# Decoding table products on the column halves of TensorE, and a sixth down tile decoded by products

## The chip, the cores and the metric

One Trainium2 chip, all eight cores, each with its own program instance and inputs. Two neighbouring cores share one of four sequences of 512 tokens; each computes the outputs of 256 of them. No core talks to another. The metric is the device time of the slowest core in microseconds (us), the median over runs.

## The reference, cut to what matters

The reference adds a Mamba-like state-space block and then a feed-forward block whose weights are entries of a table of 16 numbers.

```
x = x + ssm(ctx, layernorm(x))          # conv, 16 states, scan over 512 tokens, gate silu(z)
gate = einsum('bsh,oh->bso', ln(x), lut[gate_idx])   # o = 1376, h = 512
up   = einsum('bsh,oh->bso', ln(x), lut[up_idx])
x = x + einsum('bsh,oh->bso', silu(gate) * up, lut[down_idx])
```

All in float32. The indices (int32, 1376 x 512 twice and 512 x 1376) are inputs, so every core has to turn them into weights itself.

## The kernel before, in words

Everything is written by hand with semaphores: one instruction stream per engine, in program order, and no scheduler.

**Weights.** A table value is split into a high and a low float16 part. The 1376 rows of gate and of up are cut in 11 tiles of 128 (the last of 96): tile j has one half tile of gate and one of up. `NH` = 22 such half tiles and `JD` of the 11 down tiles are decoded *by planes* (one *step* each, `NS` = 27 steps); the other `TREE` = 6 down tiles are decoded by selection in the end stage.

**A step** (`s`): SyncE loads 1024 (768) columns of indices (`load_idx`), ScalarE makes 2^index of them (`cast`, L417), VectorE makes four planes of bits, two bytes per element, each byte read as an fp8 number (`planes`, L639). TensorE multiplies them with a table of weights (`decode`, L861). The 128 partitions hold 64 input rows twice: the upper ones ask for one half of the table, the lower ones for the other. In the kernel before, the 128 columns of weights give 64 rows of high parts and, below, the same 64 rows of low parts. A *unit* is one PSUM bank of 512 columns: 8 matmuls (4 planes x 2 bytes), two units a step. ScalarE copies each bank into `w_gu` (L405) or, half by half, into `wd_hi` and `wd_lo` (L409, L410). Three banks rotate; TensorE starts unit k when unit k - 3 was copied.

**Stages.** Up to 31 us: projections, convolution, the first steps. From 31 to 166 us: 16 states (`DS`). For each, VectorE scans four tiles (L705) over decays that ScalarE makes with exp (L426), TensorE turns the own tokens around (`turn`, L933, 8 transposes), ScalarE weighs them (L443), GpSimd makes the next state's input (L323) and adds to the sums by DMA. Between the scans the engines do steps: `SCAN_STEPS` deals them out, one or two to each state but the last. The order in ScalarE's stream is: fourth decay of a state, the copies and casts left from the state before, three decays ahead, weighing, the copies and cast of this state's first step if it has two.

Then GpSimd merges the two sums (L355, L358), VectorE builds the residual, its norm and `xn` (L793 to L814), TensorE turns `xn`, ScalarE and VectorE split it into `xt_hi` (L561) and `xt_lo` (L824). In the kernel before `xn` holds each group of 64 columns twice, so that all 128 partitions of a turned group meet high and low parts.

**End stage.** `gate_up(j)` (L976) sums each half tile over 8 groups of 64 input rows, doubled, with `xt_hi` and `xt_lo`: 16 matmuls of 256 columns. So all four products of high and low parts are there. VectorE gates (L772, L775), ScalarE makes tanh and `h_hi`, VectorE `h_lo`; `down(j, tt)` (L985) has three matmuls of 512 columns for each of two token tiles. `gate_up(j)` for j >= 4 waits until gate j - 4 has been read, and `down` runs four tiles behind. In between VectorE, ScalarE and GpSimd decode the `TREE` down tiles: `lowest_bit`, `line`s (L528, seven on ScalarE, one on VectorE, L733), three `mask`s, three `select`s (L754), `high_down`, `low_down`. `GATES` says which gates come after which of these tiles.

## Time and profile before

| | us |
|---|---|
| median of 3 runs (range) | 237.37 (236.68 to 240.19) |
| span of the profiled execution, slowest core (core 0) | 236.1 |
| spans of the eight cores | 230.2 to 236.1 |
| busy: TensorE matmul / VectorE / ScalarE / GpSimd | 207.8 / 203.2 / 177.1 / 100.6 |

A run's time is the device time of its slowest core; the span goes from the first to the last instruction of that core in the profiled execution. The rest, 1.3 us between 236.1 and the median, lies around the span. PE is TensorE, PEld its weight loads, DVE VectorE, ACT ScalarE, POOL GpSimd, SP SyncE. A matmul's duration in the trace includes its way through the array, so it is longer than the distance to the next one; what a stream of them takes is read from start to start. PEclk is the granted clock as a share of 2.4 GHz.

### The profile page before, as it was taken

The page shows a single profiled execution, that of the slowest core. Times are in us where ns is not written, and L with a number is a line of the kernel's source. Part 1 is how long each engine was busy: PE and PEld are TensorE (multiplying, and loading weights), DVE is VectorE, ACT ScalarE, POOL GpSimd, SP SyncE. Part 2 cuts the span into 40 slices and gives each one's busy share as a digit, 9 for nine tenths or more (in the row PEclk, how much of TensorE's full clock was granted, in tenths as well). Part 3 has the DMA queues.
Part 4 walks back from the last instruction along what each step waited for, and adds up shares of the span by engine and source line. Part 5 has one row for each costly group of instructions (what it writes and reads, how often), then busy time and mean ns, then how long its engine had stood idle before and what let it go on. Part 6 is the DMA issues. An engine that isn't in the chain of part 4 may idle for free. (4 is left out here: it accounts for less than half of the span.)

```text
span 236.1 us, 3168 instructions; the slowest of 8 cores (230.2 to 236.1 us)
## 1 busy us (share of the span) xinstructions
PE 207.8 (88%) x1088; PEld 115.0 (49%) x1088; DVE 203.2 (86%) x331; ACT 177.1 (75%) x288; POOL 100.6 (43%) x59
## 2 busy tenths in 40 slices
PE   7999999659994999799979975999288999999994
PEld 2442355315452354345434642344134887777861
DVE  0799699997969979999899969948999999999922
ACT  2257989817969689998997969799968788976210
POOL 0300052967585539855787648544420110111100
PEclk9999979859999799999999997699869999999999
DMA  6578323393998578989697998942000000000002
GB/s 121 117 228 299 77 110 90 99 235 69 170 297 205 127 160 240 225 179 264 169 264 159 215 211 189 178 92 89 0 0 3 1 0 4 0 3 0 0 0 89
DMA packets 13263, 29.38 MB, mean 124 GB/s; under 512 B 4384, under 2 KB 4768, under 8 KB 13248
## 3 DMA queue, kind: packets, MB, share of 16 engines
q1 hardware_dynamic: 8304, 21.40, 30.8%
q0 software_dynamic: 2016, 7.60, 18.3%
q10 hardware_dynamic: 2928, 0.19, 1.1%
q8 instruction: 8, 0.13, 0.2%
q14 instruction: 7, 0.06, 0.1%
HBM read 22.60 MB, written 0.56 MB: 98 GB/s over the span
## 5 line engine op out<-in xcount | busy, mean ns | idle before, releaser
L861 PE MATMUL bank<-plane,table 128*128 128x512 fp8e4 (+1 forms) x432 | 101.4, 394 | 3.5 <-DVE plane L639 3.1
L323 POOL TENSOR_TENSOR h<-du,b_rows 128x2048 f32<-128x2048 f32 x15 | 69.0, 4601 | 40.5 <-DVE plane L639 26.9
L705 DVE TENSOR_TENSOR_SCAN h<-bank,h 128x512 f32<-128x512 f32 x64 | 73.8, 1203 | 12.1 <-ACT bank L426 12.1
L861 PEld LDWEIGHTS bank<-plane,table 128*128 128x128 f16 x432 | 43.6, 102 | 55.5 <-issue 10.8
L639 DVE TENSOR_SCALAR plane<-idx_s,side_mask 128x1024 uint16<-128x1024 uint16 (+1 forms) x108 | 48.8, 517 | 1.0 <-ACT idx_s L417 0.8
L426 ACT ACTIVATE bank<-delta,neg_a 128x512 f32<-128x512 f32 x64 | 41.6, 687 | 1.0 <-DVE h L705 1.0
L976 PE MATMUL bank<-xt_lo,w_gu 128*128 128x256 f16 (+1 forms) x176 | 38.6, 273 | 0.6 <-DVE xt_lo L824 0.6
L976 PE MATMUL bank<-xt_hi,w_gu 128*128 128x256 f16 (+1 forms) x176 | 38.6, 273 | 0.3
L405 ACT CAST w_gu<-bank 128x512 f16<-128x512 f32 (+1 forms) x44 | 24.2, 583 | 13.6 <-PE bank L861 13.6
L933 PE MATMUL bank<-consts,h 128*128 128x128 f32 x128 | 22.0, 294 | 14.1 <-DVE h L705 12.0
L528 ACT ACTIVATE pair<-bit,lut_s,lut_d 128x512 f32<-128x512 int16 x42 | 30.7, 804 | 0.0
L417 ACT ACTIVATE idx_s<-idx_in 128x1024 uint16<-128x1024 int32 (+1 forms) x27 | 28.4, 1050 | 2.8 <-DMA idx_in<-in_idx_dn 1.9
L754 DVE COPY_PREDICATED pair<-bits,pair 128x2048 f32<-128x2048 int16 (+2 forms) x18 | 28.5, 1583 | 0.0
L933 PEld LDWEIGHTS bank<-consts,h 128*128 128x128 f32 x128 | 15.6, 146 | 21.6 <-DVE h L705 16.0
L380 POOL TENSOR_TENSOR wd<-pair,wd 128x512 f16<-128x512 f32 x6 | 7.0, 1158 | 41.5 <-ACT wd L536 41.5
L976 PEld LDWEIGHTS bank<-xt_lo,w_gu 128*128 128x128 f16 (+1 forms) x176 | 17.3, 100 | 4.1 <-DVE xt_lo L824 1.7
L976 PEld LDWEIGHTS bank<-xt_hi,w_gu 128*128 128x128 f16 (+1 forms) x176 | 17.3, 100 | 3.7 <-ACT xt_hi L561 1.0
L443 ACT ACTIVATE y_part<-bank,ct 128x512 f32<-128x512 f32 x28 | 17.6, 682 | 0.0
L985 PE MATMUL bank<-wd,h_hi 128*128 128x512 f16 (+1 forms) x44 | 14.2, 379 | 0.0
L543 ACT ACTIVATE g_tanh<-bank,sc 128x256 f32<-128x256 f32 (+1 forms) x11 | 4.8, 462 | 9.0 <-PE bank L976 8.9
L985 PE MATMUL bank<-wd,h_lo 128*128 128x512 f16 (+1 forms) x22 | 8.3, 379 | 0.0
L447 ACT COPY xpad<-bank 128x512 f32<-128x512 f32 x4 | 2.2, 588 | 7.3 <-PE bank L871 7.3
(109 smaller groups left out, 184.0 us busy)
## 6 DMA issues: line engine op xcount, KB each, us to landing
idx_in<-in_idx_gu SPq DMA_DIRECT2D x20, 512.0 KB, 5.2
b_rows<-b_scratch SPq DMA_DIRECT2D x7, 512.0 KB, 6.6
acc_d<-y_part POOLq DMA_DIRECT2D x7, 512.0 KB, 6.3
z_t<-y_part POOLq DMA_DIRECT2D x6, 512.0 KB, 7.3
idx_in<-in_idx_dn SPq DMA_DIRECT2D x10, 256.0 KB, 6.4
xg_sb<-in_x_gate SPq DMA_DIRECT2D x1, 1024.0 KB, 11.4
idx_d<-in_idx_dn POOLq DMA_DIRECT2D x1, 768.0 KB, 9.8
idx_in<-in_idx_gu SPq DMA_DIRECT2D x2, 384.0 KB, 7.0
```

What stands on the lines that cost most here:

```text
L323: pool.tensor_tensor(h[:, n % HSLOTS], du[:], b_rows[:, g % 2, n % GRP:n % GRP + 1, :].to_broadcast([P, ET, L]), ALU.mult).then_inc(S["db_ ...
L405: act.copy(w_gu[:, gu_col(s) + c:gu_col(s) + c + w], bank[DEC_BANK[k % 3]][:, 0:w])\
L417: act.activation(idx_s[:, s % 2, 0:w], idx_in[:, s % 2, 0:w], ACT.Exp, scale=LN2)\
L426: act.activation(decay_bank(n, et)[:], delta[:, et, :], ACT.Exp, scale=neg_a[:, et, n:n + 1]).then_inc(S["dec_done"], 1)
L528: act.activation(pair[:, j % 2, k, :], bit0[:, j % 2, :], ACT.Identity, scale=lut_d[:, k:k + 1], bias=lut_all[:, 2 * k:2 * k + 1]).then_in ...
L639: dve.tensor_scalar(plane[:, s % 2, q, 0:w], idx_s[:, s % 2, 0:w], abs(by), side_mask[:, 0:1], ALU.logical_shift_left if by > 0 else ALU.l ...
L705: dve.tensor_tensor_scan(h[:, n % HSLOTS, et, :], decay_bank(n, et)[:], h[:, n % HSLOTS, et, :], 0.0, ALU.mult, ALU.add).then_inc(S["scan_ ...
L754: dve.copy_predicated(dst[:, :, 0, 0, :], bits[:, i:i + 1, :].to_broadcast([P, k, HID]), dst[:, :, 1, 0, :]).then_inc(S["level"] if i == 2 ...
L861: m = pe.matmul(bank[DEC_BANK[k % 3]][:, 0:w], table[:, b * PLANES + q, :], both[:, :, b], start=(q == 0 and b == 0), stop=(q == PLANES - ...
L933: m = pe.transpose(bank[TURN_BANK[tt]][:, et * P:(et + 1) * P], h[:, n % HSLOTS, et, OWN + tt * P:OWN + (tt + 1) * P], ident)
L976: m = pe.matmul(bank[GU_BANK[j % 4]][0:r, part * TO:(part + 1) * TO], w_gu[:, c0 + g * r:c0 + (g + 1) * r], v[:, g, :], start=(k == 0), st ...
L985: m = pe.matmul(bank[OUT_BANK[tt]][:], v[0:r, j, toks], w[0:r, j, :], start=(j == 0 and i == 0), stop=(j == JT - 1 and i == 2))
```

## The change

Four things change together.

1. `decode` gives a unit another meaning: a bank holds the high parts (unit 0) or the low parts (unit 1) of 128 rows and half the columns. Each product is two matmuls of 64 weight columns, one into partitions 0 to 63 (`side` 0) and one into 64 to 127 (`side` 1). They read different columns of the plane with the same slice of the table. Built, the first of them has tile size 128 x 64 at column 0, the second at column 64; the old ones have 128 x 128. A step has 32 matmuls, not 16.
2. `xn`, `xt_hi` and `xt_lo` are no longer doubled: 4 groups of 128 rows. `gate_up` sums high x `xt_hi`, high x `xt_lo` and low x `xt_hi`, and leaves out low x `xt_lo`: 12 matmuls of 256 columns for each half tile.
3. `JD` = 6: `NS` = 28 steps, `TREE` = 5, `GATES` has six groups. `SCAN_STEPS` goes from 2, 3, 5, 7, 8, 10, 12, 13, 15, 17, 18, 20, 22, 23, 25, 27 to 2, 3, 5, 7, 8, 10, 12, 14, 15, 17, 19, 21, 22, 24, 26, 28: eleven states with two steps, not ten.
4. A down tile is copied from its banks in two whole copies, not four of 64 rows.

The names of buffers between (`beside_wd`, `beside_xt`, `under_h`) only keep places in memory.

```diff
-    JD = 5
+    JD = 6
...
-        GATES = ((0,), (1, 2), (3, 4), (5,), (6, 7), (8, 9), (10,))
+        GATES = ((0,), (1, 2), (3, 4), (5, 6), (7, 8), (9, 10))
...
             def copy_units(s):
...
+                w = unit_cols(s)
+                for part in range(2):
+                    k = unit_no(s) + part
+                    if s < NH:
+                        c = gu_col(s) + part * w
+                        dst = w_gu[:, c:c + w]
+                    else:
+                        dst = wd[:, s - NH, part, :]
                     act.wait_ge(S["unit_ready"], k + 1)
-                    if s < NH:
-                        act.copy(w_gu[:, gu_col(s) + c:gu_col(s) + c + w], bank[DEC_BANK[k % 3]][:, 0:w])\
-                            .then_inc(S["unit_copied"], 1)
-                    else:
-                        r = slice(i * HALF, (i + 1) * HALF)
-                        act.copy(wd_hi[r, s - NH, :], bank[DEC_BANK[k % 3]][0:HALF, :])
-                        act.copy(wd_lo[r, s - NH, :], bank[DEC_BANK[k % 3]][HALF:P, :]).then_inc(S["unit_copied"], 1)
+                    act.copy(dst, bank[DEC_BANK[k % 3]][:, 0:w]).then_inc(S["unit_copied"], 1)
...
-                dve.tensor_scalar(xn[:, tt], x1[:, tt].rearrange("p (g w) -> p g w", w=HALF).unsqueeze(2)
-                                  .broadcast_to([P, KG, 2, HALF]), nsc[:, 1, tt:tt + 1], nsc[:, 2, tt:tt + 1],
+                dve.tensor_scalar(xn[:, tt], x1[:, tt], nsc[:, 1, tt:tt + 1], nsc[:, 2, tt:tt + 1],
                                   ALU.add, ALU.mult).then_inc(S["xn_ready"], 1)
...
-                        both = plane[:, s % 2, q, c:c + w].bitcast(F8).rearrange("p (n two) -> p n two", two=2)
+                        both = plane[:, s % 2, q, 0:2 * w].bitcast(F8)\
+                            .rearrange("p (c side n two) -> p side c n two", c=cuts, side=2, two=2)
                         for b in range(2):
-                            m = pe.matmul(bank[DEC_BANK[k % 3]][:, 0:w], table[:, b * PLANES + q, :], both[:, :, b],
-                                          start=(q == 0 and b == 0), stop=(q == PLANES - 1 and b == 1))
+                            for side in range(2):
+                                m = pe.matmul(bank[DEC_BANK[k % 3]][side * HALF:(side + 1) * HALF, 0:w]
+                                              .rearrange("p (c n) -> p c n", c=cuts),
+                                              table[:, b * PLANES + q, part * HALF:(part + 1) * HALF],
+                                              both[:, side, :, :, b],
+                                              start=(q == 0 and b == 0), stop=(q == PLANES - 1 and b == 1))
                     m.then_inc(S["unit_ready"], 1)
...
-                    both = ((xt_hi, S["xhi_ready"]), (xt_lo, S["xlo_ready"]))
+                    c_hi = gu_col(2 * j + part)
+                    c_lo = c_hi + unit_cols(2 * j + part)
+                    terms = ((c_hi, xt_hi, S["xhi_ready"]), (c_lo, xt_hi, S["xhi_ready"]), (c_hi, xt_lo, S["xlo_ready"]))
                     if j == 0 and part == 0:
-                        order = [(g, i) for i in range(2) for g in range(KG)]
+                        order = [(c, i) for i in range(3) for c in range(ST)]
                     else:
-                        order = [(g, i) for g in range(KG) for i in range(2)]
+                        order = [(c, i) for c in range(ST) for i in (0, 2, 1)]
```

The order of instructions on two engines shows what moves. First TensorE in the scan, around the two steps of 96 rows (the last half tiles of gate and up): L933 are the eight transposes of a state, L861 the decoding. Before:

```order
L933 MATMUL bank<-consts,h 128x128 x8
L861 MATMUL bank<-plane,table 128x512 x32
L933 MATMUL bank<-consts,h 128x128 x8
L861 MATMUL bank<-plane,table 128x512 x8
L861 MATMUL bank<-plane,table 128x256 x8
L861 MATMUL bank<-plane,table 128x512 x8
L861 MATMUL bank<-plane,table 128x256 x8
L933 MATMUL bank<-consts,h 128x128 x8
L861 MATMUL bank<-plane,table 128x512 x16
```

Now (L940 the transposes, L865 the decoding):

```order
L940 MATMUL bank<-consts,h 128x128 x8
L865 MATMUL bank<-plane,table 64x512 x32
L865 MATMUL bank<-plane,table 64x384 x32
L940 MATMUL bank<-consts,h 128x128 x8
L865 MATMUL bank<-plane,table 64x384 x32
L940 MATMUL bank<-consts,h 128x128 x8
L865 MATMUL bank<-plane,table 64x512 x64
```

A state with two steps has 64 matmuls between its transposes and those of the next, not 32; the two short steps, once in one state, now lie in two, and the state behind them, which had one down step, has two.

Then ScalarE late in the scan, where down tiles are copied: L417 is a cast for a later step, L426 the decays, L443 the weighing. Before:

```order
L417 ACTIVATE idx_s<-idx_in 128x1024
L426 ACTIVATE bank<-delta,neg_a 128x512 x3
L443 ACTIVATE y_part<-bank,ct 128x512 x2
L409 CAST wd<-bank 64x512
L410 CAST wd<-bank 64x512
L409 CAST wd<-bank 64x512
L410 CAST wd<-bank 64x512
L417 ACTIVATE idx_s<-idx_in 128x1024
L426 ACTIVATE bank<-delta,neg_a 128x512
```

Now, with L419, L428, L445 and L412 for the same:

```order
L419 ACTIVATE idx_s<-idx_in 128x1024
L428 ACTIVATE bank<-delta,neg_a 128x512 x3
L445 ACTIVATE y_part<-bank,ct 128x512 x2
L412 CAST wd<-bank 128x512 x2
L419 ACTIVATE idx_s<-idx_in 128x1024
L428 ACTIVATE bank<-delta,neg_a 128x512
```

The single decay, the fourth of the next state, stands behind two copies and a cast now, and stood behind four and a cast.

Last, TensorE at the start of the end stage. Before (L953 turns `xn`):

```order
L947 MATMUL bank<-table 128x512 x8
L953 MATMUL bank<-consts,xn 128x128 x16
L976 MATMUL bank<-xt_hi,w_gu 128x256 x8
L976 MATMUL bank<-xt_lo,w_gu 128x256 x8
L976 MATMUL bank<-xt_hi,w_gu 128x256
L976 MATMUL bank<-xt_lo,w_gu 128x256
```

Now:

```order
L954 MATMUL bank<-table 128x512 x8
L961 MATMUL bank<-consts,xn 128x128 x8
L985 MATMUL bank<-xt_hi,w_gu 128x256 x8
L985 MATMUL bank<-xt_lo,w_gu 128x256 x4
L985 MATMUL bank<-xt_hi,w_gu 128x256
L985 MATMUL bank<-xt_lo,w_gu 128x256
L985 MATMUL bank<-xt_hi,w_gu 128x256 x2
```

Eight transposes are gone, and of the first half tile four matmuls on `xt_lo`; from then on three matmuls stand for each group of 128 rows, where four stood for two groups of 64.

## Rows read from the trace of the kernel before

**Rows 1.** The chain that ended last, shares of the span by line (the page's part 4).
```profile
PE bank L976 16%; PE bank L985 6%; DVE pair L754 1%; DVE xt_lo L824 1%; DVE xn L814 0%; DVE out_sb L843 0%; DVEq L89 0%; DVEq L732 0%
```

**Rows 2.** The same chain in order of time: start us, us, what.
```profile
181.68 16.11 PE bank L976 x146
...
199.08 3.49 PE bank L976 x32
...
226.52 6.50 PE bank L985 x30
```

**Rows 3.** Windows: length, busy per engine, granted clock, DMA; scan stage, states 8, 9, 13, 14.
```profile
31.00:163.00 132.00, 115.68 (x561) 58.97 (x559) 119.65 (x176) 111.67 (x179) 84.97 (x36) 0.93 0.74 176
...
103.00:110.90 7.90, 7.90 (x42) 4.09 (x41) 7.88 (x14) 6.50 (x11) 5.38 (x2) 1.00 1.03 288
110.90:117.70 6.80, 6.54 (x35) 3.33 (x33) 6.20 (x9) 6.56 (x12) 5.46 (x3) 1.00 0.67 161
...
141.00:149.90 8.90, 6.08 (x21) 2.61 (x20) 8.88 (x12) 8.80 (x15) 5.37 (x2) 0.72 0.85 179
149.90:161.00 11.10, 10.70 (x50) 5.07 (x49) 7.78 (x13) 9.34 (x15) 5.40 (x2) 0.91 0.61 120
```

**Rows 4.** Timeline of states 8 and 9: start us, us, engine, operation [idle before].
```profile
107.70 0.58 ACT L405 CAST w_gu<-bank 128x512 f16<-128x512 f32 x1 [0.81 <-PE bank L861]
...
108.38 7.07 PE L861 MATMUL bank<-plane,table 128*128 128x512 fp8e4 x32
...
114.76 1.22 DVE L705 TENSOR_TENSOR_SCAN h<-bank,h 128x512 f32<-128x512 f32 x1 [0.45 <-ACT bank L426]
```

**Rows 5.** Timeline of VectorE in the end stage.
```profile
174.28 0.81 DVE L814 TENSOR_SCALAR xn<-x,nsc 128x1024 f32<-128x1024 f32 x1
...
176.78 2.47 DVE L754 COPY_PREDICATED pair<-bits,pair 128x2048 f32<-128x2048 int16 x1
179.14 2.48 DVE L824 TENSOR_TENSOR xt_lo<-bank,xt_hi 128x512 f16<-128x512 f32 x4
...
193.00 0.43 DVE L775 SCALAR_TENSOR_TENSOR q_gate<-bank,q_gate 128x256 f32<-128x256 f32 x1
...
200.78 0.42 DVE L775 SCALAR_TENSOR_TENSOR q_gate<-bank,q_gate 128x256 f32<-128x256 f32 x1
...
204.92 0.37 DVE L724 TENSOR_SCALAR bit<-idx_d 128x512 int16<-128x512 int16 x1
205.32 0.55 DVE L733 TENSOR_SCALAR pair<-bit,lut_d,lut_s 128x512 f32<-128x512 int16 x1
...
208.64 0.42 DVE L775 SCALAR_TENSOR_TENSOR q_gate<-bank,q_gate 128x256 f32<-128x256 f32 x1
```

**Rows 6.** Groups by line and form: xcount | busy us, mean ns | idle before.
```profile
L861 PE MATMUL bank<-plane,table 128*128 128x512 fp8e4 x416 | 99.9, 399 | 3.5 <-DVE plane L639 3.1 <-ACT wd L410 0.4
...
L933 PE MATMUL bank<-consts,h 128*128 128x128 f32 x128 | 22.0, 294 | 14.1 <-DVE h L705 12.0 <-ACT y_part L443 1.9 <-ACT gz L503 0.2
...
L976 PEld LDWEIGHTS bank<-xt_lo,w_gu 128*128 128x128 f16 x160 | 15.3, 98 | 4.0 <-DVE xt_lo L824 1.7
...
L976 PEld LDWEIGHTS bank<-xt_hi,w_gu 128*96 128x96 f16 x16 | 2.0, 123 | 0.1
...
L654 DVE TENSOR_SCALAR delta<-xpad,cw,vec 128x512 f32<-128x512 f32 x2 | 1.1, 543 | 0.0
...
L754 DVE COPY_PREDICATED pair<-bits,pair 128x2048 f32<-128x2048 int16 (+2 forms) x18 | 28.5, 1583 | 0.0
...
L409 ACT CAST wd<-bank 64x512 f16<-64x512 f32 x10 | 5.8, 576 | 1.8 <-PE bank L861 1.6
```

**Rows 7.** Timeline of the last two states of the scan and the merge.
```profile
147.31 9.27 PE L861 MATMUL bank<-plane,table 128*128 128x512 fp8e4 x32 [0.34 <-DVE plane L639]
...
156.02 1.22 DVE L705 TENSOR_TENSOR_SCAN h<-bank,h 128x512 f32<-128x512 f32 x1 [2.64 <-ACT bank L426]
...
165.06 2.35 POOL L358 TENSOR_TENSOR acc_d<-acc_d,z_t 128x1024 f32<-128x1024 f32 x1
```

More of the change, by code:

```diff
@@ L78, in gu_col, with unit_cols @@
         return sum(width(t) for t in range(s))
-    def units(s):
-        return [(c, min(512, width(s) - c)) for c in range(0, width(s), 512)]
+    def unit_cols(s):
+        return width(s) // 2
     def unit_no(s):
-        return sum(len(units(t)) for t in range(s))
+        return 2 * s
     b_d = nc.dram_tensor("b_scratch", [DS, L], F32, kind="Internal").ap()
@@ L176, in mamba_ffn @@
             idx_s = sb("idx_s", [P, 2, KG * P], U16, stack=decoding)
-        xn = sb("xn", [P, TT, KG, 2, HALF])
-        xt_hi = sb("xt_hi", [P, KG, TO], F16)
-        xt_lo = sb("xt_lo", [P, KG, TO], F16)
+        xn = sb("xn", [P, TT, HID])
+        xt_hi = sb("xt_hi", [P, ST, TO], F16)
+        xt_lo = sb("xt_lo", [P, ST, TO], F16)
+        sb("beside_xt", [P, TT * HID + ST * TO])
         g_tanh = sb("g_tanh", [P, RING, TO])
@@ L558, in _ @@
                 line(1, k)
-            for g in range(KG // 2):
+            for g in range(ST // 2):
                 act.wait_ge(S["xnt_ready"], g + 1)
@@ L821, in _ @@
             select(0, 0)
-            for g in range(KG // 2):
+            for g in range(ST // 2):
                 dve.wait_ge(S["xhi_ready"], g + 1)
@@ L849, in decode @@
             def decode(s):
-                for i, (c, w) in enumerate(units(s)):
-                    k = unit_no(s) + i
+                w, cuts = unit_cols(s), ST if s < NH else 1
+                for part in range(2):
+                    k = unit_no(s) + part
                     if k >= 3:
@@ L950, in _ @@
                 pe.wait_ge(S["xn_ready"], tt + 1)
-                for g in range(KG // 2):
+                for g in range(ST // 2):
                     for a in range(2):
+                        c = 2 * g + a
                         m = pe.matmul(bank[3 + g][:, (a * TT + tt) * P:(a * TT + tt + 1) * P],
-                                      xn[:, tt, 2 * g + a].rearrange("p two w -> p (two w)"), ident, is_transpose=True,
+                                      xn[:, tt, c * P:(c + 1) * P], ident, is_transpose=True,
                                       start=(tt == 0 and a == 0), stop=(tt == TT - 1 and a == 1))
@@ L965, in gate_up @@
                 for part in range(2):
-                    c0 = gu_col(2 * j + part)
-                    both = ((xt_hi, S["xhi_ready"]), (xt_lo, S["xlo_ready"]))
+                    c_hi = gu_col(2 * j + part)
+                    c_lo = c_hi + unit_cols(2 * j + part)
+                    terms = ((c_hi, xt_hi, S["xhi_ready"]), (c_lo, xt_hi, S["xhi_ready"]), (c_hi, xt_lo, S["xlo_ready"]))
                     if j == 0 and part == 0:
-                        order = [(g, i) for i in range(2) for g in range(KG)]
+                        order = [(c, i) for i in range(3) for c in range(ST)]
                     else:
-                        order = [(g, i) for g in range(KG) for i in range(2)]
-                    for k, (g, i) in enumerate(order):
-                        v, ready = both[i]
+                        order = [(c, i) for c in range(ST) for i in (0, 2, 1)]
+                    for k, (c, i) in enumerate(order):
+                        c0, v, ready = terms[i]
                         if j == 0 and part == 0:
-                            pe.wait_ge(ready, g // 2 + 1)
+                            pe.wait_ge(ready, c // 2 + 1)
                         m = pe.matmul(bank[GU_BANK[j % 4]][0:r, part * TO:(part + 1) * TO],
-                                      w_gu[:, c0 + g * r:c0 + (g + 1) * r], v[:, g, :],
-                                      start=(k == 0), stop=(k == 2 * KG - 1))
+                                      w_gu[:, c0 + c * r:c0 + (c + 1) * r], v[:, c, :],
+                                      start=(k == 0), stop=(k == 3 * ST - 1))
                 m.then_inc(S["gu_ready"], 1)
```

13 lines of the change are left out of this document (6 added, 7 removed).

## Prediction

> **What bounds the kernel now.** I read the chain of waits first, because it names the end. By [rows 1] its only long members are the TensorE matmuls of gate and up (L976, 16% of the span) and of down (L985, 6%). The chain in order of time [rows 2] shows why: from 181.7 to 233.0 us TensorE never waits. Thirty-two gate/up matmuls take 3.49 us, so 109 ns each from start to start; the thirty down matmuls at the end take 6.50 us, so 217 ns each. In this last stage the number of matmuls is the time.
>
> Next I read the windows [rows 3]. In the scan stage (31 to 163 us) nothing is so clear: TensorE is busy 115.7 of 132 us, VectorE 119.7, ScalarE 111.7. TensorE has 16.3 us free there, and that is all. The timeline inside one state [rows 4] shows the loop: TensorE decodes two steps (32 matmuls, 108.38 to 115.3, 216 ns each), ScalarE waits 0.81 us for the last bank of the state before, then casts and makes decays, and VectorE waits 0.45 us for the fourth decay. A state with two steps lasts 7.9 us, one with one step 6.8 us [rows 3].
>
> Last I read VectorE's timeline in the end stage [rows 5]. None of its rows has idle time ahead of it: it works through masks and selections of six down tiles and gates the results of TensorE between them. It is hardly in the chain, but it is the next in line, and its gates feed TensorE.
>
> **The change, part by part.**
>
> Gate and up matmuls. Each of 22 half tiles now sums 12 products, not 16, so 88 of 352 are gone, all of the same shape. At 109 ns [rows 2] this is 9.6 us in all. I count it in two pieces. The first half tile (j = 0, gate) was held by VectorE, so I work it out by its waits. The `xn` operations write 512 columns, not 1024: 0.81 us each [rows 5]; between half of that and nothing saved, nearest is an operation of the same kind on 512 columns at 0.54 us [rows 6], so 0.27 each, 0.5 together. `xt_lo` has two subtractions, not four, of 2.48 us together [rows 5]: 1.24 saved. The selection of 2.47 us between them stays. The chain's 146 matmuls from 181.68 [rows 2] are the last two on `xt_lo` and nine more half tiles, so the first half tile ended at 181.9. It now ends near 180.1: **-1.8 us**. ScalarE's copies of `xt_hi` and the transposes are halved too, but the subtraction behind the selection is what ends last, so they are worth nothing more. The other 21 half tiles lose four matmuls each, 84 x 109 ns = **-9.2 us**.
>
> Does VectorE keep up? `gate_up(5)` waits for gate 1, `gate_up(7)` for gate 3, `gate_up(9)` for gate 5. The second operations of these gates end at 193.4, 201.2 and 209.1 before [rows 5]. All move up by the 1.8 us; gate 5 moves by another 0.87, since tile 5 of the tree is gone and with it the lowest bit and the line that stood there, 0.37 and 0.55 us that overlap by some hundredths [rows 5]. So they are ready at 191.6, 199.4 and 206.4. TensorE wants them at 180.1 + 9 x 1.31 + 1.30 = 193.2, then at 201.0, and at 208.9. The margins are 1.6, 1.6 and 2.5 us, no wait. The removed tile frees some 6 us on VectorE (28.5 / 6 = 4.75 us of selections [rows 6] alone), which come after these points: they only keep VectorE off the end. All together the end stage gives -11.0 us. By the same sum the old stage ends at 181.9 + 21 x 1.75 + 66 x 0.217 = 233.0; the chain has 226.52 + 6.50 = 233.0.
>
> Decoding. A step had 16 matmuls of 128 columns of weights by 512; it now has 32 of 64 columns of weights by 512, in 16 pairs, one of a pair for each column half of the array. There are 28 steps, not 27. Nothing in the trace shows two matmuls side by side, so the pair has bounds: 216 ns if the halves run together, 432 ns if one after the other. I take 216, and the reasons are these. A pair needs four instructions, two loads and two matmuls; the gate/up rows show that TensorE gets through exactly this number in 2 x 109 = 218 ns, loads of 98 ns included [rows 2, 6]. The load of 96 columns takes 123 ns in the same stage [rows 6], longer than that of 128, and its matmuls still follow each 109 ns, so a slower load need not show. With 216 the decoding of all steps takes 26 x 3.46 + 2 x 2.6 = 95.0 us instead of 91.6.
>
> No row has two matmuls in two halves. The Trainium skill (TensorE: Matmul & The Clock Gate, Part 3, packing small matmuls) says that matmuls whose outputs lie in different column groups run concurrently, and gives 2.38 times for three column tiles; no run here shows it yet. The Trainium skill's list of what overlaps, in the same section, speaks against the change: a load overlaps a matmul in flight only when the row group differs, and both halves use all rows. For the whole array the trace disagrees, since 98 ns of load are hidden within 109 [rows 2, 6]; for halves this rule would give rival 1 below.
>
> The extra step. One more of the fifteen states has two steps: 7.9 - 6.8 = **+1.1 us** [rows 3]. Its planes, cast, copies and two index transfers on SP's queue are inside that difference; the queue had its turn in both kinds of state.
>
> Down copies. A down tile took four copies of 64 rows, 0.58 us each; now it takes two of 128 rows, each as long as a gate/up copy, 0.58 [rows 4, 6]: 1.15 us of ScalarE per tile. This counts where VectorE waits for ScalarE. States 13 and 14 last 8.9 and 11.1 us [rows 3], 4.2 us above two ordinary ones, and in the second VectorE waits 2.64 us for a decay [rows 7] that stands behind four such copies. Part of it is the clock: the granted clock is 0.72 on average in the first of these windows [rows 3], so TensorE ran at 1.2 instead of 2.4 GHz for a part of it, and the 32 matmuls that follow take 9.27 instead of 7.07 us [rows 4, 7]. Before it fell TensorE had only the turns to do, after a state with one step. State 12 now has two steps, so TensorE pauses less. Between nothing and 4.2 I take **-2.4 us**. The last state can't give more: its end waits for the merge on GpSimd, which ends at 167.4 [rows 7] and hangs on the ScalarE work of state 14.
>
> Changes of tiling. TensorE goes from whole matmuls to halves and back 30 times in the scan. At worst each lets the pipe run empty: a decoding matmul lasts 0.40 us and the next starts after 0.22 [rows 6], so 0.18 each, 5.4 us; at best the waits for scans that stand there anyway (12 us [rows 6]) hide all. I take **+1.5 us**. The Trainium skill (TensorEngine Tiling, Tiling Modes, Key Properties) says that changing the tiling mode drains the engine; by that rule it would be the worst case, 5.4 us and a sum 3.9 us higher. The trace of this kernel has no such change between decoding and turns.
>
> Sum: 236.1 (span) - 11.0 + 1.1 - 2.4 + 1.5 = 225.3. The median of the runs, 237.4, is 1.3 above the span of the profiled execution; so 226.6, rounded 226.5.
>
> **Rivals.**
> 1. Loads of a half are not hidden. The weight load needs the half array that is still working, and each pair costs 216 + 98 = 314 ns. Decoding grows by 3.4 + 448 x 0.098 = 47.3 us, of which 16.3 fit into TensorE's free time; +31 - 11 = +20: 257 us. It decides from an extra 53 ns a pair (448 x 0.053 + 3.4 - 16.3 = 11), a pair of 269 ns: above that the kernel is slower than before. For it: a pair needs two loads, and no row shows a load into one half while the other half works. Against: loads are hidden in every dense stretch of this trace. The Trainium skill's rule on row groups is this rival.
> 2. The halves run one after the other. Then decoding is 190 us: +98.4 - 16.3 - 11 = +71: 308 us. For it: every matmul of this trace begins at column 0, so nothing shows two side by side. Against: only that the four instructions fit.
> 3. The scan gives most back. Pairs of 230 to 250 ns and full drains put 5 to 10 us on a stage in which three engines are above 84%: 231 to 237 us. For it: ScalarE already waits 0.81 us for TensorE in a two-step state [rows 4].
> 4. VectorE becomes the bound of the end stage. It has 1.6 us of margin; should it slip by 3 us against TensorE, for instance because ScalarE hands it the pairs of a tile later, the end is 1.5 us later: 228 us. For it: no row of VectorE there has idle time ahead of it.
>
> **How the numbers follow.** The forecast 0.60 (own range 221 to 231); rival 4 0.07; rival 3 0.12, less than half of it still over 2% faster; rival 1 0.07; rival 2 0.10; a time below 220, if the late states of the scan all fall to 7.9 and no drain shows, 0.04. A measurement tells about 2%, that is 232.6 and 242.1. Faster: 0.60 + 0.07 + 0.04 + 0.04 = 0.75. Within 2%: 0.07. Slower: 0.10 + 0.07 and a little of rival 3: 0.18. The range for 8 in 10 leaves out rivals 1 and 2 but for a hundredth or two, and 0.03 below: 219 to 240.
>
> **What would show it.** Right: in the scan 64 half matmuls in about 7 us, two-step states still near 7.9; in the end stage 24 gate/up matmuls in 2.62 us without waits, 264 in all, and an end stage that is 11 us shorter, with the chain still on TensorE; states 13 and 14 below 9 us. Wrong: 64 half matmuls in 10 us (rival 1) or 14 us (rival 2), with VectorE and ScalarE waiting for banks; idle time of gate/up behind `q_gate` (rival 4); ScalarE's waits for decoded banks grown from a few to over 20 us (rival 3).

## The result, and the profile after

The changed kernel takes **229.42 us** (median of 4 runs, 228.74 to 230.82) against 237.21 of the kernel before on the same chip (4 runs, 236.68 to 240.19). The ratio is 0.966, with an interval of 0.962 to 0.971: 7.8 us faster. The forecast was 226.5 us, 2.9 us too low and inside its range. In the profiled execution the spans of the cores go from 219.8 to 229.0 us. In some executions of any of these kernels the cores of one die take longer at a lower granted clock; ratios and intervals leave those out, medians and ranges do not.

To compare the stages I read the same marks on VectorE's timeline of all eight cores and took the median over the cores (us). The 16 states go from the first scan to the end of the last; the last stage goes to the start of the last output rows:

```
                         before   after    change
first scan starts         32.16   33.07     +0.9
the 16 states            130.95  132.85     +1.9
merge                      0.83    0.73     -0.1
residual, norm, xn         9.40    8.87     -0.5
until xt_lo                4.75    3.54     -1.2
until the last output     51.42   42.25     -9.2
```

The last three stages were forecast at -0.5, -1.2 and -9.2: they hold to a tenth. The scan stage was forecast 0.2 us longer and is 1.9 us longer. The first line is scatter between cores (30.9 to 37.6 us after, 31.4 to 34.1 before); in a second profile of the changed kernel it is 32.62.

The shares of the chain, part 4 of the page, answer to [rows 1]. Gate and up are now L985 and down is L994:

```profile
PE bank L985 12%; PE bank L994 6%; DVE pair L756 1%; DVE xt_lo L825 0%; DVE out_sb L844 0%; DVE xn L816 0%; DVEq L89 0%
```

And the same chain in order of time, on core 5, beside [rows 2] (start us, us, what):

```profile
183.70 12.18 PE bank L985 x110
195.88 1.30 PE bank L994 x6
197.18 2.62 PE bank L985 x24
...
219.38 6.49 PE bank L994 x30
225.87 0.03 issue
```

No wait stands in it. 110 matmuls are 12.18 us, 111 ns each; 24 take the place of 32 and last 2.62 us, not 3.49. VectorE's rows ahead of this chain answer to [rows 5]:

```profile
179.53 0.54 DVE L816 TENSOR_SCALAR xn<-x,nsc 128x512 f32<-128x512 f32 x1
179.99 2.48 DVE L756 COPY_PREDICATED pair<-bits,pair 128x2048 f32<-128x2048 int16 x1
...
182.34 1.31 DVE L825 TENSOR_TENSOR xt_lo<-bank,xt_hi 128x512 f16<-128x512 f32 x2
```

`xn` costs 0.54 us as the nearest row had said, and the selection still stands between it and `xt_lo`.

In the scan, TensorE's timeline (core 5) answers to [rows 4]: start us, us, engine, operation.

```profile
90.22 7.10 PE L865 MATMUL bank<-plane,table 128*64 128x512 fp8e4 x64
97.25 1.17 PE L940 MATMUL bank<-consts,h 128*128 128x128 f32 x8
98.34 7.10 PE L865 MATMUL bank<-plane,table 128*64 128x512 fp8e4 x64
105.37 1.09 PE L940 MATMUL bank<-consts,h 128*128 128x128 f32 x8
```

From 98.34 to 105.37 two steps are decoded: 64 half matmuls in 7.03 us, where 32 whole ones took 6.9. In the start times of the single matmuls the two of a pair lie 3 to 4 ns apart, and pairs follow each other every 216 ns. So the two halves of the array work at the same time, or a half matmul is twice as fast as a whole one; experiment 1 rules the second out. The groups by line, beside [rows 6]:

```profile
L865 PE MATMUL bank<-plane,table 128*64 128x512 fp8e4 (+1 forms) x896 | 103.8, 391 | 4.9 <-DVE plane L641 4.9
...
L865 PEld LDWEIGHTS bank<-plane,table 128*64 128x64 f16 x896 | 52.7, 114 | 50.8 <-issue 11.8
...
L412 ACT CAST w_gu<-bank 128x512 f16<-128x512 f32 (+1 forms) x44 | 24.5, 585 | 13.1 <-PE bank L865 12.9
...
L940 PE MATMUL bank<-consts,h 128*128 128x128 f32 x128 | 20.3, 286 | 7.4 <-DVE h L707 6.8
...
L412 ACT CAST wd<-bank 128x512 f16<-128x512 f32 x12 | 6.8, 586 | 6.6 <-PE bank L865 6.6
```

A load of 64 columns takes 114 ns, longer than the 98 ns of 128 columns in [rows 6]. One after the other, two would need 228 ns and not fit into 216; but the loads of a pair also start 3 to 4 ns apart and run side by side, so that 896 of them keep the load path busy for only 52.7 us. ScalarE's wait for banks of down tiles grew from 1.6 to 6.6 us: its copies are shorter, and TensorE is what it now waits for.

The time that the scan stage gained and lost is in its states. A state lasts from its first scan to that of the next; these are means over the eight cores of one profiled execution each, so that they add (us):

```
                    states 0-5   6-12    13     14    15     sum
before                  55.2     51.7    8.4   10.5   5.6   131.4
changed                 55.5     53.0    9.5    9.9   4.6   132.5
changed, 2nd profile    55.7     53.5    9.4   10.0   4.6   133.2
whole_jd6               54.1     53.0   10.5   10.5   5.6   133.7
halves_jd5              55.3     53.7    8.3    8.9   4.6   130.7
four_copies             55.7     53.1    9.8   10.5   5.6   134.7
deal_short_pair         55.2     54.2    8.3    9.9   4.6   132.3
state15_first           55.2     53.2    9.4    8.3   4.6   130.6
both                    55.2     53.5    8.8    8.1   4.6   130.1
state15_merge           55.6     53.4   10.1    8.5   4.6   132.2
both_merge              55.2     53.7    9.0    8.2   4.6   130.6
tiny_whole              57.4     55.0   10.1   10.0   4.6   137.1
halves_apart            57.6     58.0    9.1   10.1   4.7   139.6
```

Two profiles of the same kernel differ by 0.7 in the sum, so a difference below that says nothing. State 13 got longer, and neither it (9.5) nor state 14 (9.9) fell below 9 as the prediction wanted. The experiments take these two apart.

### The profile page after: what moved, and what is told of

It reads as the page before. It is cut to its first block and busy times, and to the rows that moved or that the text cites. A ratio compares the mean times of both kernels' runs of the same rounds, so it can differ in the third digit from the quotient of the medians.

```text
span 229.0 us, 3880 instructions; the slowest of 8 cores (219.8 to 229.0 us)
## 1 busy us (share of the span) xinstructions
PE 202.2 (88%) x1456; PEld 114.1 (50%) x1456; DVE 196.7 (86%) x325; ACT 166.7 (73%) x271; POOL 99.2 (43%) x58
## 5 line engine op out<-in xcount | busy, mean ns | idle before, releaser
L865 PE MATMUL bank<-plane,table 128*64 128x512 fp8e4 (+1 forms) x896 | 103.8, 391 | 4.9 <-DVE plane L641 4.9
L865 PEld LDWEIGHTS bank<-plane,table 128*64 128x64 f16 x896 | 52.7, 114 | 50.8 <-issue 11.8
L641 DVE TENSOR_SCALAR plane<-idx_s,side_mask 128x1024 uint16<-128x1024 uint16 (+1 forms) x112 | 51.0, 522 | 0.9 <-ACT idx_s L419 0.7
L428 ACT ACTIVATE bank<-delta,neg_a 128x512 f32<-128x512 f32 x64 | 41.8, 692 | 0.1
L412 ACT CAST w_gu<-bank 128x512 f16<-128x512 f32 (+1 forms) x44 | 24.5, 585 | 13.1 <-PE bank L865 12.9
L419 ACT ACTIVATE idx_s<-idx_in 128x1024 uint16<-128x1024 int32 (+1 forms) x28 | 29.5, 1054 | 1.6 <-DMA idx_in<-in_idx_dn 0.9
L985 PE MATMUL bank<-xt_hi,w_gu 128*128 128x256 f16 (+1 forms) x176 | 29.9, 273 | 0.6 <-ACT xt_hi L563 0.5
L940 PE MATMUL bank<-consts,h 128*128 128x128 f32 x128 | 20.3, 286 | 7.4 <-DVE h L707 6.8
L530 ACT ACTIVATE pair<-bit,lut_s,lut_d 128x512 f32<-128x512 int16 x35 | 25.5, 804 | 0.0
L985 PE MATMUL bank<-xt_lo,w_gu 128*128 128x256 f16 (+1 forms) x88 | 23.6, 273 | 0.7 <-DVE xt_lo L825 0.7
L756 DVE COPY_PREDICATED pair<-bits,pair 128x2048 f32<-128x2048 int16 (+2 forms) x15 | 23.3, 1556 | 0.0
L940 PEld LDWEIGHTS bank<-consts,h 128*128 128x128 f32 x128 | 13.9, 140 | 16.4 <-DVE h L707 9.3
L985 PEld LDWEIGHTS bank<-xt_hi,w_gu 128*128 128x128 f16 (+1 forms) x176 | 17.4, 100 | 3.5 <-issue 0.8
L445 ACT ACTIVATE y_part<-bank,ct 128x512 f32<-128x512 f32 x28 | 17.6, 685 | 0.0
L994 PE MATMUL bank<-wd,h_hi 128*128 128x512 f16 (+1 forms) x44 | 14.2, 379 | 0.0
L412 ACT CAST wd<-bank 128x512 f16<-128x512 f32 x12 | 6.8, 586 | 6.6 <-PE bank L865 6.6
L985 PEld LDWEIGHTS bank<-xt_lo,w_gu 128*128 128x128 f16 (+1 forms) x88 | 8.6, 100 | 2.8 <-DVE xt_lo L825 1.3
L904 PE MATMUL bank<-xdbl,dt_sb 16*128 16x512 f32 x8 | 6.2, 946 | 3.0 <-ACT xdbl L471 3.0
L994 PE MATMUL bank<-wd,h_lo 128*128 128x512 f16 (+1 forms) x22 | 8.3, 379 | 0.0
```

Of the source, the lines that this page charges most:

```text
L412: act.copy(dst, bank[DEC_BANK[k % 3]][:, 0:w]).then_inc(S["unit_copied"], 1)
L419: act.activation(idx_s[:, s % 2, 0:w], idx_in[:, s % 2, 0:w], ACT.Exp, scale=LN2)\
L428: act.activation(decay_bank(n, et)[:], delta[:, et, :], ACT.Exp, scale=neg_a[:, et, n:n + 1]).then_inc(S["dec_done"], 1)
L530: act.activation(pair[:, j % 2, k, :], bit0[:, j % 2, :], ACT.Identity, scale=lut_d[:, k:k + 1], bias=lut_all[:, 2 * k:2 * k + 1]).then_in ...
L641: dve.tensor_scalar(plane[:, s % 2, q, 0:w], idx_s[:, s % 2, 0:w], abs(by), side_mask[:, 0:1], ALU.logical_shift_left if by > 0 else ALU.l ...
L756: dve.copy_predicated(dst[:, :, 0, 0, :], bits[:, i:i + 1, :].to_broadcast([P, k, HID]), dst[:, :, 1, 0, :]).then_inc(S["level"] if i == 2 ...
```

## The experiments

Eleven variants ran, and the changed kernel again, each beside runs of the kernel before on the same chip, which are the measure of its ratio: 237.91 us for `halves_apart`, `low_low`, `halves_jd5` and `whole_jd6`; 238.47 for `state15_first`, `deal_short_pair`, `both` and `four_copies`; 238.62 for the rest. All edits are to the changed kernel, but for that of `whole_jd6`.

**1. Are the halves concurrent only as neighbours?** `halves_apart` orders a unit by sides: eight matmuls into one half, then eight into the other.

```diff
-                    for q in range(PLANES):
...
-                        for b in range(2):
-                            for side in range(2):
+                    for side in range(2):
+                        for q in range(PLANES):
...
+                            for b in range(2):
```

> Same matmuls as the changed kernel, but in a bank all eight products of the lower column half come first and then all eight of the upper, so neighbours in the stream use the same half. Theory (two matmuls overlap only when neighbours lie in different halves): 64 half matmuls of a two-step state take about 14 us instead of 7.0, the time goes to about 300 us. Rival (a matmul of 64 weight columns is simply twice as fast, or TensorE finds the other half by looking ahead): still 7.0 us and about 229.

Measured: 235.28 us in the only run, spans of 230.0 to 233.5, end stage unchanged at 42.25, the 16 states 139.8 instead of 132.9. TensorE's timeline of core 5:

```profile
62.76 8.17 PE L865 MATMUL bank<-plane,table 128*64 128x512 fp8e4 x64
70.86 1.09 PE L926 MATMUL bank<-consts,x 128*128 128x128 f32 x8
```

64 half matmuls in 8.10 us, against 7.03 interleaved. The start times show why it is neither serial (13.8) nor free: behind the turns four matmuls of one half run alone, some 216 ns apart, and then the other half joins in, 6 to 30 ns behind its partner; 28 pairs go on at 223.5 ns on average, and the last four matmuls of the second half run alone again. So TensorE takes up instructions of the other half about four matmuls ahead. The sum fits: 8 x 0.216 + 28 x 0.2235 = 7.99. A half matmul that runs alone still takes 216 ns, so it is not twice as fast by itself: what halves the time is that two run at once. My theory that only neighbours run together is wrong; interleaving is worth 1.07 us for each two steps, and 6 to 7 us of the scan stage.

**2. Is a gate/up matmul in the end stage worth its 109 ns?** `low_low` puts the fourth product back, low x `xt_lo`, in 128-row groups.

```diff
-                        order = [(c, i) for c in range(ST) for i in (0, 2, 1)]
+                        order = [(c, i) for c in range(ST) for i in (0, 2, 1, 3)]
```

> The changed kernel with the fourth product, low x xt_lo, put back: 16 gate/up matmuls a half tile, 352 in all. Theory (the end stage is bound by the number of matmuls): +88 x 109 ns = +9.6 us, about 239, all of it between the end of xt_lo and the last output. Rival (part of the 9.6 us came from elsewhere, VectorE already sets the pace): +5 or less.

Measured: 239.23 us (238.62 to 240.89, 4 runs), ratio 1.010, 1.003 to 1.017. The end stage takes 51.86 us, 9.61 more, and 88 x 0.109 is 9.6. The chain of core 5 has the old rhythm (gate and up are L986 here):

```profile
182.19 16.55 PE bank L986 x150
198.75 1.29 PE bank L995 x6
200.04 3.49 PE bank L986 x32
```

So the 88 matmuls left out are the whole gain of this stage behind `xt_lo`, and with them the change would be a loss of about 1%.

**3. What does the sixth down tile cost, and what does it buy?** `halves_jd5` has the halves and the three products with the old `JD`; `whole_jd6` is the other corner, the kernel before with the sixth tile and the new deal of steps. The edit shown is that of `halves_jd5`; that of `whole_jd6` is its reverse, in the kernel before.

```diff
-    JD = 6
+    JD = 5
...
-        GATES = ((0,), (1, 2), (3, 4), (5, 6), (7, 8), (9, 10))
+        GATES = ((0,), (1, 2), (3, 4), (5,), (6, 7), (8, 9), (10,))
```

> The changed kernel with five down tiles by planes, six by selection, as before. Theory (the sixth tile is needed because VectorE becomes the bound of the shorter end stage): the scan gets 1.5 to 2 us shorter, the end stage some 5 to 6 us longer with waits of gate/up and down matmuls for q_gate and h_lo, total about 233. Rival (VectorE has room, the sixth tile only costs): 227.5.

> The kernel before with six down tiles by planes: whole-width decoding, doubled values, 16 gate/up matmuls, 27 to 28 steps. Theory (the sixth tile is bought in the scan and pays only once gate/up is shorter): +1.5 to +3 us against before, about 239.5, the scan longer, the end stage the same 51.4 us. Rival (less VectorE work in the end stage helps already): 235 to 237.

`halves_jd5`: 234.6 us (233.13 to 235.33, 5 runs; no interval). Its end stage takes 47.44 us on every core to 0.05, 5.2 more than the changed kernel's. In the profiled execution two cores had a granted clock of 0.948 and 16 states of 133.4 and 132.7 us; the other six took 127.8 to 130.9. Its chain lies on VectorE, by the shares in part 4 of its page, and TensorE waits for VectorE in the end stage of core 7, 180 to 226 us (who waited for what: us in total, times, longest):

```profile
DVE pair L755 9%; DVE q_gate L773 2%; PE bank L993 1%; DVE h_lo L782 1%; DVE bits L743 1%; DVE q_gate L776 1%; DVE bit L725 0%; DVE xt_lo L824 0%; DVE pair L734 0%; DVE out_sb L843 0%; DVE xn L815 0%; ACT h_hi L550 0%; DVEq L89 0%; DVEq L754 0%
```

```profile
PE bank L993 <- DVE h_lo L782: 3.5, 3, 2.4
PE bank L984 <- DVE q_gate L776: 0.9, 1, 0.9
```

Six tiles of selection are too many once TensorE needs only 12 matmuls. Its 16 states take 130.39 us, 2.5 less than the changed kernel's. `whole_jd6`: 240.63 us (240.49 to 243.74, 4 runs), ratio 1.018, 1.009 to 1.027. Its end stage is the 51.42 us of before to the hundredth; its 16 states, 133.52 us, are 2.6 longer. Both pairs give nearly the same price: **the extra step costs about 2.5 us, not 1.1**, and with three products it buys 5.2. By the means over the cores it is 2.3 in the one pair and 1.8 to 2.5 in the other.

The means in the table above say where. From before to `whole_jd6`, states 6 to 12 gain 1.3 us, which is my 1.1, and state 13 gains 2.1 on top; states 0 to 5, dealt alike, are 1.1 shorter, which nothing here explains. From `halves_jd5` to the changed kernel states 6 to 12 gain nothing; state 13 gains 1.2 and state 14 1.0. Part of the reason for state 13 shows in the changed kernel on core 3, where state 13 is 10.9 us long (the windows: length, busy per engine, granted clock, DMA share, GB/s; then the timeline):

```profile
120.00:130.00 10.00, 10.00 (x98) 5.65 (x96) 9.55 (x15) 9.49 (x17) 7.49 (x3) 1.00 0.89 226
130.00:140.00 10.00, 7.60 (x64) 4.54 (x60) 9.05 (x15) 9.27 (x16) 7.71 (x4) 0.88 0.85 203
140.00:150.00 10.00, 10.00 (x72) 4.89 (x68) 7.03 (x11) 5.48 (x10) 5.36 (x2) 0.78 0.95 172
150.00:160.00 10.00, 8.42 (x76) 4.55 (x76) 9.47 (x13) 9.49 (x16) 5.42 (x2) 1.00 0.83 168
```

```profile
132.39 2.79 PE L865 MATMUL bank<-plane,table 128*64 128x384 fp8e4 x32
...
139.63 9.43 PE L865 MATMUL bank<-plane,table 128*64 128x512 fp8e4 x64
...
143.29 0.59 ACT L412 CAST wd<-bank 128x512 f16<-128x512 f32 x1 [1.94 <-PE bank L865]
145.65 0.58 ACT L412 CAST wd<-bank 128x512 f16<-128x512 f32 x1 [1.77 <-PE bank L865]
...
147.80 1.22 DVE L707 TENSOR_TENSOR_SCAN h<-bank,h 128x512 f32<-128x512 f32 x1 [2.98 <-ACT bank L428]
```

Between 131.0 and 139.6 us TensorE has one short step of 384 columns and the turns. The granted clock falls (from 1.00 to 0.88 and 0.78 in the means of the windows: part of each lay at 1.2 GHz), the next two steps take 9.43 us instead of 7.10, ScalarE waits 1.94 and 1.77 us for their banks, and VectorE 2.98 us for the decay that stands behind the copies. The other cores bear it out: on the five whose clock falls within state 12, state 13 lasts 9.6 to 11.1 us, on the other three 8.0 to 8.7. In the second profile six have the fall and take 9.4 to 9.6; the other two take 9.3, where ScalarE waits 1.32 us for an index transfer, and 8.3. The clock is not all of it. In `whole_jd6` the three cores without a fall take 9.2 us, where the kernel before took 7.9 on four of five such cores.

**4. What holds states 13 and 14?** `state15_first` lets GpSimd make the input of state 15 before it sends off the sum of state 13; `deal_short_pair` puts both short steps into one state again; `both` has the two edits.

```diff
             for n in range(1, DS):
-                if n == DS - 1:
-                    add(n - 2)
                 state(n)
-                if 2 <= n < DS - 1 and n != 3:
+                if 2 <= n and n != 3:
                     add(n - 2)
```

```diff
+        SCAN_STEPS[11] = 20
```

> The changed kernel with one swap on GpSimd: the input of state 15 (L325) is made before the sum of state 13 is sent off, as for all other states, not after it. Theory (state 14 lasts 10.1 us because GpSimd waits for ScalarE's weighing of state 13 and then works during VectorE's planes, which take 4.7 to 5.1 us instead of 3.2): state 14 falls by 1.5 to 2 us, total -1.5 to -2 against the changed kernel. Rival (state 14 is long because TensorE's clock has fallen or the merge comes later instead): 0 to +1.

> The changed kernel with SCAN_STEPS[11] = 20 instead of 21: state 10 has one step, the two steps of 96 rows lie together in state 11. Theory (with the short step alone in state 11 TensorE has so little to do that its granted clock falls, and the 64 matmuls of state 13 take over 8 us): state 13 falls from 9.6 to about 8 us in the median core, total -1 to -1.5. Rival (the fall has nothing to do with the deal): no change within 0.5 us.

> Both of these at once. If the two stalls are independent: -2.5 to -3.5 us against the changed kernel, 226 to 227, some 4.5% under the kernel before. If one hides behind the other: -1.5 to -2.

In the changed kernel, on core 4, whose clock stays high in this stretch, state 14 reads so:

```profile
148.38 0.85 POOL L340 DMA_DIRECT2D z_t<-y_part  x1 [4.04 <-ACT y_part L445]
...
148.94 4.85 POOL L325 TENSOR_TENSOR h<-du,b_rows 128x2048 f32<-128x2048 f32 x1
...
150.62 1.22 DVE L707 TENSOR_TENSOR_SCAN h<-bank,h 128x512 f32<-128x512 f32 x1 [0.45 <-ACT bank L428]
...
151.76 5.10 DVE L641 TENSOR_SCALAR plane<-idx_s,side_mask 128x1024 uint16<-128x1024 uint16 x8
...
154.23 7.10 PE L865 MATMUL bank<-plane,table 128*64 128x512 fp8e4 x64 [1.57 <-DVE plane L641]
...
156.78 4.55 DVE L707 TENSOR_TENSOR_SCAN h<-bank,h 128x512 f32<-128x512 f32 x4
```

GpSimd waits 4.04 us for the weighed output of state 13, and makes the input of state 15 (148.94 to 153.79) while VectorE begins on eight planes. They take 5.10 us, but not because all of them are slower. The first of them alone reads:

```profile
151.76 2.33 DVE L641 TENSOR_SCALAR plane<-idx_s,side_mask 128x1024 uint16<-128x1024 uint16 x1
```

It ends at 154.08, 0.3 us after GpSimd's product, and the other seven take 0.47 us each, as planes do when GpSimd is idle. So one plane is held until the product is done. The first plane takes 1.8 to 2.3 us on all eight cores. State 1 has the same on every core, before and after: there one plane lasts 4.02 to 4.05 us, and ends 0.3 us after the product (core 0 before, core 4 after). Core 5 of `state15_first`:

```profile
151.45 4.53 POOL L325 TENSOR_TENSOR h<-du,b_rows 128x2048 f32<-128x2048 f32 x1 [4.45 <-DVE plane L639]
...
156.31 3.23 DVE L639 TENSOR_SCALAR plane<-idx_s,side_mask 128x1024 uint16<-128x1024 uint16 x8
...
161.62 2.35 POOL L357 TENSOR_TENSOR z_t<-z_t,y_part 128x1024 f32<-128x1024 f32 x1 [4.76 <-DMA z_t<-y_part]
```

The product now lies beside the scans and the planes take 3.23 us: state 14 falls from 9.9 to 8.3. Part of it is given back, since the merge now waits for the DMA of that sum (last row; the merge stage grew from 0.73 to 2.09). Measured: 226.99 us (226.54 to 227.77, 6 runs), ratio 0.954, 0.948 to 0.959. So the changed kernel's surplus over 8.3 in state 14 was this order on GpSimd, and neither the clock nor the copies.

`deal_short_pair`: 228.46 us (227.13 to 229.76, 6 runs), ratio 0.960, 0.953 to 0.966. State 13 falls from 9.5 to 8.3, and no core's clock is low in states 11 to 13 any more: the fall does hang on the deal. But states 6 to 12 rise by 1.2 (state 12 alone from 7.6 to 8.6), at the full clock. On six of the eight cores ScalarE's cast now waits 1.8 to 2.3 us in state 12, by the profile on five of them for the transfer of indices, and VectorE's planes wait for the cast. On core 3:

```profile
141.57 1.06 ACT L420 ACTIVATE idx_s<-idx_in 128x1024 uint16<-128x1024 int32 x1 [2.30 <-DMA idx_in<-in_idx_dn]
```

On the other two cores state 12 takes 7.8 us. The sum is no different from the changed kernel's within the scatter of 0.7. `both`: 226.32 us (225.44 to 228.27, 6 runs), ratio 0.952, 0.945 to 0.958; it can't be told from `state15_first`.

**5. What are the shorter copies worth?** `four_copies` copies a down tile in four pieces of 64 rows again.

```diff
-                    act.copy(dst, bank[DEC_BANK[k % 3]][:, 0:w]).then_inc(S["unit_copied"], 1)
+                    if s < NH:
+                        act.copy(dst, bank[DEC_BANK[k % 3]][:, 0:w]).then_inc(S["unit_copied"], 1)
+                    else:
+                        act.copy(dst[0:HALF], bank[DEC_BANK[k % 3]][0:HALF, 0:w])
+                        act.copy(dst[HALF:P], bank[DEC_BANK[k % 3]][HALF:P, 0:w]).then_inc(S["unit_copied"], 1)
```

> The changed kernel with each down bank copied in two copies of 64 rows again, so four a tile. Theory of the prediction (the relief of ScalarE is worth 2.4 us): the states 12 to 14 get 2 to 3 us longer, total about 231.5. Rival (ScalarE waits for TensorE's banks there, so the shorter copies only end its waiting earlier): under 0.7 us.

Measured: 232.0 us (230.94 to 233.13, 4 runs), ratio 0.974, 0.965 to 0.984. The last scans of states 14 and 15, on core 4:

```profile
156.46 1.22 DVE L711 TENSOR_TENSOR_SCAN h<-bank,h 128x512 f32<-128x512 f32 x1 [1.97 <-ACT bank L432]
...
165.86 1.22 DVE L711 TENSOR_TENSOR_SCAN h<-bank,h 128x512 f32<-128x512 f32 x1 [0.90 <-ACT bank L432]
```

With two copies the first of these waits is 0.45 us and the second is none (rows of core 4 above). Over all states the means are 1.5 to 2.2 us longer with four copies, 1.0 of it in state 15; the 16 states by their median are 1.1 to 1.2 longer. I had put 2.4 us on states 13 and 14 and nothing on 15.

**6. The changed kernel again, and the fix without its price.** `after_again` is the changed kernel, unedited. `state15_merge` has the order of `state15_first` and merges state 14's output into `acc_d` instead of `z_t`, so the first addition need not wait for the late DMA. `both_merge` adds the deal of `deal_short_pair`.

```diff
-                pool.wait_ge(S["y_odd"], 16 * (DS // 2 - 2))
-                pool.tensor_tensor(z_t[:], z_t[:], y_part[:, (DS - 2) % YSLOTS], ALU.add).then_inc(S["merged"], 1)
-                pool.wait_ge(S["merged"], 1)
                 pool.wait_ge(S["y_even"], 16 * (DS // 2 - 1))
+                pool.tensor_tensor(acc_d[:], acc_d[:], y_part[:, (DS - 2) % YSLOTS], ALU.add).then_inc(S["merged"], 1)
+                pool.wait_ge(S["merged"], 1)
+                pool.wait_ge(S["y_odd"], 16 * (DS // 2 - 2))
```

> The changed kernel once more, unedited, so that the variants of this call stand beside it on one chip: 229 to 230 us, a ratio near 0.966.

> state15_first with GpSimd's two last additions re-ordered: first acc_d += y_part of state 14, then acc_d += z_t, so that only the second waits for the DMA of state 13. Theory (in state15_first the 1.9 us gained in state 14 are partly given back because the merge waits 4.2 us for that DMA and VectorE's acc_d then starts 2.1 instead of 0.7 us after the last scan): the distance falls to about 1 to 1.5 us, total 2 us or more under the changed kernel. Rival (the merge is not what VectorE waits for): as state15_first.

> The same with the short steps dealt together in state 11. If the parts add up: 2.5 to 4 us under the changed kernel of this call, about 226.

`after_again`: 230.08 us (228.42 to 230.44, 6 runs), ratio 0.962, 0.958 to 0.967. `state15_merge`: 228.4 us (226.59 to 231.7, 6 runs), ratio 0.955, 0.950 to 0.960; the merge stage is 1.29, not 2.09; its total is 1.7 us below `after_again`, where I had expected 2 or more. `both_merge`: 227.23 us (225.67 to 228.97, 6 runs), ratio 0.952, 0.946 to 0.957, 2.9 us below `after_again` on the same chip. It and `both` have the lowest ratios; they can't be told from each other or from `state15_first`.

**7. What does a change of tiling cost?** `tiny_whole` puts one whole matmul of 8 columns between the two units of each step. Its result is overwritten; it is only there for the change.

```diff
+                        if part == 1 and q == 0:
+                            pe.matmul(bank[DEC_BANK[k % 3]][:, 0:8], table[:, 0, :], table[:, 0, 0:8], start=True, stop=True)
```

> The changed kernel with one matmul of 128 weight columns by 8 columns between the two banks of each step (28 in all; it writes 8 columns of a bank that the next unit overwrites), so two more changes between whole and halves a step. Theory (a change costs 94 ns of TensorE, as the distances between turns and decoding show): the 64 half matmuls of a two-step state take 7.03 + 4 x 0.094 + the tiny ones, 7.5 us; two-step states get 0.4 to 0.5 us longer, total +3 to +6. Rival (the 94 ns come from the float32 turns and not from the change of tiling): 7.1 us, total within 1.

Measured: 235.88 us (2 runs, 232.93 and 238.84; no interval), spans 227.3 to 231.1 in the first, the 16 states 137.0 us, 4.0 longer than in `after_again`, 0.15 us for each of the 26 steps in them. On core 5:

```profile
69.22 1.92 PE L867 MATMUL bank<-plane,table 128*64 128x512 fp8e4 x16
71.07 0.18 PE L860 MATMUL bank<-table 128*128 128x8 f16 x1
71.18 1.92 PE L867 MATMUL bank<-plane,table 128*64 128x512 fp8e4 x16
```

The last pair of a unit starts 311 ns before the tiny matmul, 95 ns more than before another pair; the next pair follows it by 110 ns, and the one after that by 240. A tiny matmul so costs 0.23 us of TensorE, its own time included. In the changed kernel the steps between decoding and turns are 310 and 203 ns, in the kernel before 216 and 109 ns: 94 ns each way. The second instruction behind a change is late too: the second turn follows the first by 164 ns, not 109, and the second pair the first by 240, not 216. Together a state's two changes cost 94 + 55 + 94 + 24 = 267 ns where nothing else waits, 4.0 us of TensorE in 15 states. Part of that lies in waits that stand there anyway.

## Why the prediction was right, and where it was not

- **Gate and up matmuls, -9.2 us**: right. 42.25 against 51.42 us, and `low_low` takes exactly that away.
- **`xn` and `xt_lo`, -1.8 us**: right, 0.53 + 1.21 = 1.74.
- **VectorE keeps up** in the end stage: right, and only because of the sixth tile. `halves_jd5` shows what rival 4 describes, with 5.2 us. My margins of 1.6 us were those of the kernel with five tiles to select.
- **Halves at 216 ns a pair**: right; rivals 1 and 2 are refuted, and so is rival 3 for the pairs. Its sign could not have told: ScalarE's waits for decoded banks were 15.2 us in all on the slowest core before, not a few, and are 19.5 now. Loads of 114 ns are hidden. I had counted the two loads of a pair one behind the other; the trace has them side by side. The Trainium skill (TensorE: Matmul & The Clock Gate, Part 3) lets a load overlap a matmul in flight only when the row group differs; both halves use all rows here, and the trace disagrees, with loads that start beside a matmul of 379 ns and are done 110 to 114 ns later. The same part has tiles work concurrently, each further one some 4 ns behind; the trace agrees (3 to 4 ns).
- **Changes of tiling, +1.5 us**: about right. The work on TensorE is 4.0 us, by 133 ns for each change on average and not 180. By `tiny_whole`, where 0.15 of 0.23 us reaches the time, some 2.7 us of it would show; by what the down copies leave of `halves_jd5`'s -0.6 it is 0.9 to 1.6. The Trainium skill (TensorEngine Tiling, Tiling Modes, Key Properties) says that a change of mode drains the engine; the trace agrees that it costs something, 118 to 149 ns, and not the full 180.
- **Down copies, -2.4 us**: about -1.5 to -2.2 by `four_copies`, but its parts were misplaced. "The last state can't give more" was wrong: state 15 fell from 5.6 to 4.6 us, since its last scan did wait 0.9 us for ScalarE. And state 14 stays at 9.9, held by GpSimd's product, which lets a plane of VectorE wait, and which I had not looked at. This term and the one before were forecast at -0.9 together; `halves_jd5` against before shows -0.6.
- **The extra step, +1.1 us: this is the step that failed.** It cost about 2.5 us. The difference between a two-step and a one-step state was to price it, index transfers included. States 6 to 12, where the step is put, do grow by 1.3 in `whole_jd6`, but the new deal also left one state with a single short step late in the scan. I had argued that TensorE would pause less there because state 12 has two steps; the pause moved one state ahead, the clock fell in state 12 on five of eight cores, and state 13 grew to 9.5 us. `deal_short_pair` took that fall away and lost as much to a wait for the indices, so a deal can cost through the transfers too, beyond the difference between two states. How much of the 2.5 us is the clock stays open: in `whole_jd6` state 13 is 1.3 us longer on most cores without a fall too, and in the halves pair 1.0 us lies in state 14, where GpSimd's product holds the planes.

The sum of the scan terms was +0.2; `halves_jd5` (-0.6) and the extra step (+2.5) make the +1.9 that was measured. Of the 2.9 us between forecast and result this is 1.7. The rest is 0.9 us of a later start of the scan, where the change touches nothing and cores and profiles scatter by more, and the distance of the slowest core from the median; no experiment here tells what makes that distance. Why the clock spares three of eight cores before state 13 (two in the second profile) is open too. That the total came within 2.9 us is in part luck: state 15 gave 1.0 us where nothing was forecast, against states 13 and 14, which stayed above 9.

## What to carry to other kernels

Where a stage is a chain of equal matmuls without waits, their count times their spacing is its time, and a term left out is worth exactly that; check which engine is second, and relieve it in the same change. Price an added step by the state it lands in and by the pauses that the new deal leaves elsewhere on TensorE. When a state is longer than its work, look also at which operations of two engines run side by side, and at each single one: the sum of eight planes hid that one of them stood still. Moving one GpSimd instruction gave some 2 us here.

## What the hardware showed that was not expected

- Two 64-column halves of the array run fully side by side, and so do their loads (114 ns each, 3 to 4 ns apart): 216 ns for a pair of 512-column matmuls, as long as the two alternate. In blocks of eight, TensorE reaches about four matmuls ahead into the other half, and 64 take 8.10 us, not 7.03.
- A change between whole and half tiles costs 94 ns on either side, and the second instruction behind it is late by another 24 ns (halves) or 55 ns (turns).
- A plane of VectorE (uint16, 1024 columns, 0.47 us) that meets a GpSimd product waits until it is done: 2.33 us for the first of eight, which take 5.10 us instead of 3.23. The product itself takes 4.85 us there and 4.53 beside scans. Scans of VectorE (1.20 us each) are not held: in `state15_first` three run beside it at 1.20.
- A copy by ScalarE of 64 rows takes 0.58 us and one of 128 rows 0.59: the rows cost nothing here, the second instruction does.
